# Sorted edge tiles of 127 with the carry in row 128, brought by a transfer in layer 1

**Profile.** The page is one execution under the profiler, slowest core; times in us unless marked ns, Lnnn a source line. Parts: engine busy times, 40 slices in busy tenths (PEclk is TensorE's granted clock), DMA queues, the critical chain, the costliest instruction groups (busy, mean ns, idle before and its releaser), DMA issues.

```text
span 2071.5 us, 35415 instructions
## 1 busy us (share of the span) xinstructions
PE 1426.2 (69%) x8172; PEld 1109.6 (54%) x8172; DVE 1468.3 (71%) x4838; ACT 1092.3 (53%) x2973; POOL 1119.0 (54%) x1051
## 2 busy tenths in 40 slices
PE   7777488888888888865555513333333379999998
PEld 3566366666666666654434313333333357777776
DVE  8777768888888888846556545555555458888887
ACT  0667357777776767733333311111111159999998
POOL 2366554444444444337777677777777633333332
PEclk9888689999998989975555556666666789999999
DMA  4577333333333333311111123333333346555563
GB/s 122 236 302 281 126 121 121 121 121 120 120 122 119 121 121 121 101 43 44 44 45 43 42 56 60 58 60 58 55 59 60 75 140 201 199 202 199 198 203 125
DMA packets 134719, 246.68 MB, mean 119 GB/s; under 512 B 33639, under 2 KB 47721, under 8 KB 131734
## 3 DMA queue, kind: packets, MB, share of 16 engines
q1 hardware_dynamic: 94678, 195.17, 27.4%
q0 software_dynamic: 40000, 51.04, 12.1%
HBM read 118.15 MB, written 123.17 MB: 116 GB/s over the span
## 4 chain that ended last, share of the span: by engine, by line
PE 37%; issue 20%; POOL 17%; DVE 14%; DMA 6%; ACT 4%; POOLq 1%; DVEq 0%; ACTq 0%; SPq 0%
PE pb L1544 8%; PE pb L1537 8%; POOL xs_room L795 5%; DMA meta_tab<-row_stage,move_idx 4%; POOL x_tab L752 4%; POOL agg_tab L809 4%; PE pb L1405 4%; PE pb L1518 3%; PE pb L1430 3%; PE pb L1530 2%; DVE a_stat L915 2%; POOL g L742 2%; PE pb L1423 2%; PE pb L1328 2%; POOL meta_tab L668 2%
## 5 line engine op out<-in xcount | busy, mean ns | idle before, releaser
L695 POOL DMA_INDIRECT xin<-in_x_dram,slots_a x200 | 208.1, 1041 | 281.6 <-issue 256.9
L1518 PE MATMUL pb<-hot,same 128*128 128x128 f32 x800 | 148.9, 371 | 286.2 <-DVE hot L1255 254.9
L1518 PEld LDWEIGHTS pb<-hot,same 128*128 128x128 f32 x800 | 144.4, 284 | 290.4 <-issue 290.4
L795 POOL DMA_INDIRECT xs_room<-x_tab,slots_d x200 | 196.1, 981 | 63.0 <-issue 61.2
L1544 PE MATMUL pb<-w2m,hid_room 128*128 128x128 f32 x1568 | 191.2, 275 | 0.8 <-DVE ar L1291 0.8
L1537 PE MATMUL pb<-agg,w1m 128*128 128x512 f32 x392 | 188.2, 603 | 1.3 <-ACT agg L1824 1.3
L1544 PEld LDWEIGHTS pb<-w2m,hid_room 128*128 128x128 f32 x1568 | 182.9, 192 | 1.5 <-DVE ar L1291 1.0
L809 POOL DMA_INDIRECT agg_tab<-xs_room,e_rows x100 | 157.7, 1577 | 37.8 <-issue 29.9
L1812 ACT COPY xs_room<-pb 128x512 f32<-128x512 f32 x25 | 14.7, 586 | 306.1 <-PE pb L1518 306.1
L668 POOL DMA_INDIRECT meta_tab<-row_stage,move_idx x100 | 100.5, 1005 | 125.8 <-DVE move_idx L952 60.7
L1600 ACT ACTIVATE ar<-ar,a_bias,a_rstd 128x128 f32<-128x128 f32 x392 | 161.1, 485 | 0.0
(11 more groups left out here) (226 smaller groups left out, 3837.7 us busy)
## 6 DMA issues: line engine op xcount, KB each, us to landing
g_tab<-same SPq DMA_DIRECT2D x23, 1105.0 KB
agg_tab<-same SPq DMA_DIRECT2D x29, 872.0 KB
ax<-in_x_dram SPq DMA_DIRECT2D x98, 256.0 KB, 3.0
x_tab<-ar SPq DMA_DIRECT2D x98, 256.0 KB, 2.1
ar<-agg_tab SPq DMA_DIRECT2D x98, 256.0 KB, 2.9
out_dram<-xin SPq DMA_DIRECT2D x98, 256.0 KB, 2.4
ax<-x_tab SPq DMA_DIRECT2D x50, 256.0 KB, 2.7
ae<-x_tab SPq DMA_DIRECT2D x48, 256.0 KB, 2.7
```

Source lines behind the costliest of these rows:

```text
L695: gp.indirect_dma_start(out=rows[:, k, j], out_offset=None, in_=x, in_offset=bass.IndirectOffsetOnAxis(ap=slots_a[:, k, j, c:c + 1], axis= ...
L795: gp.indirect_dma_start(out=rows[:, k, j], out_offset=None, in_=x1_tab, in_offset=bass.IndirectOffsetOnAxis(ap=slots_d[:, k, j, c:c + 1], ...
L1518: last = te.matmul(pb[k][0:P, j * D:(j + 1) * D], same4[:, k, i, j * P:(j + 1) * P], msg2[:, 0, i, 0:D], start=(i == 0), stop=(i == U - 1))
```

**Old kernel.**

- time, median of 3 runs: 2070.92 us (2068.85 to 2075.27)
- the profiled execution's time / span: 2073.21 us / 2071.5 us
- busy PE / DVE / ACT / POOL over the span: 69% / 71% / 53% / 54%
- 100 us inside layer 1 (from 500 to 600 us): busy PE / DVE / ACT / POOL: 86.21 / 84.69 / 70.32 / 47.68 us
- the same 100 us: granted PE clock, DMA share: 0.93, 0.39
- from 100 to 250 us (`places`): busy PE / DVE / ACT / POOL: 100.38 / 108.37 / 92.89 / 88.89 us

**Computes.**

```python
def gat_layer(x, W, a, src, dst, n_nodes, concat):
    h = x @ W
    f = h.shape[-1]
    s_src = h @ a[:f]
    s_dst = h @ a[f:]
    score = s_src[src] + s_dst[dst]
    edge_e = jnp.exp(-jax.nn.leaky_relu(score, ALPHA))
    rowsum = jax.ops.segment_sum(edge_e, src, num_segments=n_nodes)
    msg = jax.ops.segment_sum(edge_e[:, None] * h[dst], src, num_segments=n_nodes)
    h_prime = msg / (rowsum[:, None] + EPS)
    return jax.nn.elu(h_prime) if concat else h_prime
...
heads = [gat_layer(x, W1[i], a1[i], src, dst, N, True) for i in range(W1.shape[0])]
x_ = jnp.concatenate(heads, axis=1)
h = gat_layer(x_, W2, a2, src, dst, N, False)
h = jnp.where((deg == 0.0)[:, None], x, h)
return jax.nn.elu(h)
...
x = _layernorm(x + _L0_gnn_ref(...))
x = _layernorm(x + _L1_gnn_ref(...))   # cosine mask, segment_sum over dst, two-layer network
```

**Patch.** A tile holds 127 edges; partition 127 of layer 1's messages holds the sum of the tile before (of its last row), which a DMA of SP copies there from `agg` (`carry_on`). `same` gets a 128th row whose key is that of the tile before. The second product and, in layer 1, the matrix `carry` are gone. Layer 2 keeps its products with `carry`. The number of tiles (100) and turns (25) stays. A division by 127 takes the place of a shift in `places`. In `layer1` the steps of PE, DVE, ACT and SP stand in another order.

```diff
+    EDGES = P - 1
...
+            def carry_on(turn, j):
+                sp.wait_ge(agg_ready, turn * U + (j + 1))
+                sp.dma_start(msg[EDGES:P, j % 2], agg[EDGES - 1:EDGES, (j - 1) % U]).then_inc(carried, 16)
...
             def layer1(turn, k, use):                      # SP
...
+                if more:
+                    keep(turn + 1, k, use)
+                carry_on(turn, 2)
+                if more:
+                    kept(turn + 1)
+                chunk(0)
+                carry_on(turn, 3)
+                chunk(1)
+                if more:
+                    carry_on(turn + 1, 0)
+                chunk(2)
+                if more:
+                    carry_on(turn + 1, 1)
+                chunk(3)
...
-                v.tensor_scalar(tile_i[:], pos_i[:], 7, None, ALU.logical_shift_right)
-                v.tensor_scalar(pos128[:], pos_i[:], float(TS), None, ALU.mult).then_inc(pos_step, 1)
-                dve.wait_ge(pos_step, turn + 1)
+                v.tensor_scalar(pos128[:], pos[:], float(TS), None, ALU.mult)
+                v.tensor_scalar(tile_of[:], pos[:], -float(EDGES // 2), 1.0 / EDGES, ALU.add, ALU.mult).then_inc(pos_step, 1)
+                dve.wait_ge(pos_step, turn * 3 + 1)
+
+                v.tensor_scalar(tile_of[:], tile_of[:], float(3 * 2 ** 22), None, ALU.add).then_inc(pos_step, 1)
+                dve.wait_ge(pos_step, turn * 3 + 2)
+                v.tensor_scalar(tile_of[:], tile_of[:], -float(3 * 2 ** 22), 1.0 - EDGES * TS, ALU.add, ALU.mult).then_inc(pos_step, 1)
+                dve.wait_ge(pos_step, turn * 3 + 3)
...
-            def same_keys(turn, w, count):
+            def same_keys(turn, w, count, carried_too):
...
+                if not carried_too:
+                    v.tensor_tensor(same_of[w], rows, own, ALU.is_equal).then_inc(same_ready, 1)
+                    return
                 v.tensor_tensor(same_of[w], rows, own, ALU.is_equal)
                 v.scalar_tensor_tensor(carry_of[w], rows, not_last[:], prior, ALU.add, ALU.is_equal).then_inc(same_ready, 1)
...
             def layer1(turn, k, use):                      # DVE, the end of a turn
...
                 if more:
                     scores_of(turn + 1)
+                    same_keys(turn + 1, 0, turn + 2, False)
                 moments(2)
+                if more:
+                    message(turn + 1, 0)
+                elu(turn, 3)
+                if more:
+                    message(turn + 1, 1)
                 sums(3)
-                elu(turn, 3)
                 parts(3)
-                if more:
-                    same_keys(turn + 1, 0, turn + 2)
                 moments(3)
                 if more:
-                    message(turn + 1, 0)
-                    message(turn + 1, 1)
                     mean(turn + 1, 0)
...
             def add_up(turn, j):                           # PE
...
                 pe.wait_ge(agg_ready, turn * U + (j + 1))
+                pe.wait_ge(carried, turn * (16 * U) + (16 * j + 16))
                 for side in range(2):
-                    o = pb[6 + side][0:P, 0:HALF]
-                    te.matmul(o, same[:, j], halves(msg[:, j % 2])[:, side], start=True, stop=False)
-                    last = te.matmul(o, carry[:, j], halves(agg[:, (j - 1) % U])[:, side], start=False, stop=True)
+                    last = te.matmul(pb[6 + side][0:P, 0:HALF], same[:, j], halves(msg[:, j % 2])[:, side], start=True, stop=True)
```

More of the change, by code:

```diff
@@ L131, in build_gnn @@
         base = sb("base", [HH, 2])
-        pos_i = sb("pos_i", [P, U], I32)
-        tile_i = sb("tile_i", [P, U], I32)
+        pos = sb("pos", [P, U])
         pos128 = sb("pos128", [P, U])
+        tile_of = sb("tile_of", [P, U])
         move_idx = sb("move_idx", [P, 2, U], I32)
@@ L253, in build_gnn @@
         xs_free = sem("xs_free")
+        carried = sem("carried")
         x_turned = sem("x_turned")
@@ L296, in build_gnn @@
         h2 = sb("h2", [P, U, D])
+        own_key, prior_key = h2[:, 0], h2[:, 1]
         hex2 = sb("hex2", [P, U, D])
@@ L510, in _ @@
                 sp.wait_ge(moved[j], 16 * TURNS)
-            sp.dma_start(meta_in[:], meta_tab.rearrange("(p t) c -> p t c", t=TS)[:, 0:T]).then_inc(meta_loaded, 16)
+            sp.wait_ge(consts_ready, 2)
+            sp.dma_start(meta_in[0:EDGES], meta_tab.rearrange("(p t) c -> p t c", t=TS)[0:EDGES, 0:T]).then_inc(meta_loaded, 16)
             def keep(turn, k, use):
@@ L515, in keep @@
                 sp.dma_start(xs_all[:, ds(turn * (U * D), U * D)], xs[:, k].rearrange(flat)).then_inc(xs_kept, 16)
-                sp.wait_ge(xs_kept, turn * 16 + 16)
-                sp.sem_inc(xs_free, 1)
             def next_a(group, i):
@@ L528, in store_a, with kept @@
                 sp.dma_start(rows_of(x1_tab, chunk_of(group, i)), ar[:, w, i].rearrange(flat)).then_inc(a_stored[w][i], 16)
+            def carry_on(turn, j):
+                sp.wait_ge(agg_ready, turn * U + (j + 1))
+                sp.dma_start(msg[EDGES:P, j % 2], agg[EDGES - 1:EDGES, (j - 1) % U]).then_inc(carried, 16)
+            def kept(turn):
+                sp.wait_ge(xs_kept, turn * 16 + 16)
+                sp.sem_inc(xs_free, 1)
             def layer1_first(turn, k, use):
+                carry_on(0, 0)
                 keep(0, 0, 0)
@@ L533, in layer1_first, with chunk @@
                     next_a(1, i)
+                kept(0)
+                carry_on(0, 1)
             def layer1(turn, k, use):
                 w = 0 if k is None else 1 - k
-                if k is not None:
-                    keep(turn + 1, k, use)
[L539 to L542, removed]
+                more = k is not None
+                def chunk(i):
+                    if i < chunks_of(turn):
+                        store_a(turn, w, i)
+                        if more and (not isinstance(turn, int) or (turn + 2 < TURNS and i < chunks_of(turn + 2))):
+                            next_a(turn + 2, i)
+                if more:
+                    keep(turn + 1, k, use)
+                carry_on(turn, 2)
[10 more added lines that the diff above has]
+                chunk(3)
             ahead_to_chunks(sp, layer1_first, layer1)
@@ L639, in _ @@
             gp.affine_select(out=shift[:], in_=ones[0:P, 0:P], compare_op=ALU.is_equal, fill=0.0, base=-1,
-                            pattern=[[-1, P]], channel_multiplier=1)
-            gp.affine_select(out=wrap[:], in_=ones[0:P, 0:P], compare_op=ALU.is_equal, fill=0.0, base=P - 1,
+                            pattern=[[-1, P]], channel_multiplier=1).then_inc(pool_step, 1)
+            pool.wait_ge(pool_step, 3)
+            gp.affine_select(out=shift[:], in_=shift[:], compare_op=ALU.not_equal, fill=0.0, base=-(EDGES - 1),
+                            pattern=[[1, P]], channel_multiplier=0).then_inc(pool_step, 1)
+            pool.wait_ge(pool_step, 4)
+            gp.affine_select(out=shift[:], in_=shift[:], compare_op=ALU.not_equal, fill=1.0, base=-2 * EDGES,
+                            pattern=[[1, P]], channel_multiplier=1)
+            gp.affine_select(out=own_key, in_=ident[:], compare_op=ALU.not_equal, fill=0.0, base=-2 * EDGES,
+                            pattern=[[1, P]], channel_multiplier=1)
+            gp.affine_select(out=prior_key, in_=ones[0:P, 0:P], compare_op=ALU.is_equal, fill=0.0, base=EDGES - P * (EDGES - 1),
                             pattern=[[-1, P]], channel_multiplier=P)
-            gp.affine_select(out=pick_last[:], in_=ones[0:P, 0:P], compare_op=ALU.is_equal, fill=0.0, base=-(P - 1),
+            gp.memset(meta_in[:], 0)
+            gp.affine_select(out=wrap[:], in_=ones[0:P, 0:P], compare_op=ALU.is_equal, fill=0.0, base=EDGES - 1,
+                            pattern=[[-1, P]], channel_multiplier=P)
+            gp.affine_select(out=pick_last[:], in_=ones[0:P, 0:P], compare_op=ALU.is_equal, fill=0.0, base=-(EDGES - 1),
                             pattern=[[0, P]], channel_multiplier=1)
@@ L648, in _ @@
             pool.wait_ge(zero_ready, 1)
-            gp.affine_select(out=not_last[:], in_=zero[:, 0:1], compare_op=ALU.is_equal, fill=-4.0 * N, base=-(P - 1),
+            gp.affine_select(out=not_last[:], in_=zero[:, 0:1], compare_op=ALU.is_equal, fill=-4.0 * N, base=-(EDGES - 1),
                             pattern=[[0, 1]], channel_multiplier=1)
@@ L945, in places @@
                 dve.wait_ge(ranks_done, turn * U + (U + 2))
-                v.tensor_tensor(pos_i[:], found[:, :, 0], found[:, :, 1], ALU.add).then_inc(found_kept, 1)
+                v.tensor_tensor(pos[:], found[:, :, 0], found[:, :, 1], ALU.add).then_inc(found_kept, 1)
                 dve.wait_ge(found_kept, turn + 2)
-                v.tensor_scalar(tile_i[:], pos_i[:], 7, None, ALU.logical_shift_right)
-                v.tensor_scalar(pos128[:], pos_i[:], float(TS), None, ALU.mult).then_inc(pos_step, 1)
-                dve.wait_ge(pos_step, turn + 1)
```

(70 more changed lines are left out.)

**Forecast.** DVE's list was taken to bound layer 1's turn: at best 0.74 + 2.22 = 2.96 us, less 0.7, gives 2.3 us a turn, 57 us in all; with 5 us taken back in the sort, 2019 us (1990 to 2056).

**Outcome.** The kernel now needs 0.62% more time.

The changed kernel takes 2081.59 us (median of 12 runs, 2076.21 to 2106.87); the kernel before took 2071.8 us beside it. The ratio is 1.0062, 95% interval [1.0035, 1.009]: slower by 0.6%. The profiled executions have spans of 2071.5 us before and 2078.8 us after, 7.3 us apart.

A forecast was written before the change was run, and what follows sets the result against it.

The forecast's parts named there:

- the 2.22 us: Layer 1, turn's end: DVE's wait for the next turn's first tile sum; writing messages earlier should fill most of it.
- DVE's list sets the turn: Layer 1: DVE and PE both busy about 85%, but DVE's timeline is gapless except for 2.22 us at the turn's end.
- 57 us: Layer 1's whole predicted gain, 2.3 us a turn, after 0.7 us a turn lost to the longer chain.
- The carry's transfer: Layer 1, tile to tile: one product, two copies and a transfer, some 4.3 us a link, 17 us for four tiles.
- a loss of 0.7 us a turn: Layer 1: counted against the gain for the longer chain, with about 1 us of slack a link and chunks in the queue.
- the forecast's strongest way to the slower side: Layer 1: carries land 4 us after issue behind chunks, chain 26 us a turn, kernel near 2095 us; chance of slower 0.13.
- The 4.8 us a turn of PE: Layer 1: half of PE's sums taken off, 9.6 us in two turns.
- DVE's comparison for the carry matrix: Layer 1: the comparison that makes the carry matrix comes off DVE, 0.74 us a turn.
- mostly slack: Layer 1: PE's saved 4.8 us a turn were, as such, expected to be mostly slack afterwards.
- The sort: Two more dependent DVE steps ahead of the moves, which POOL awaits for 60.7 us of its idle time; 5 us lost.

**Why the prediction was wrong.**

It forecast 2019 us (1990 to 2056); the kernel takes 2081.59 us, 0.6% more than before.

**The main cause.** The new order of PE's list puts the sum of a turn's tile 3 behind the next turn's scores. The scores wait for a copy that ACT makes only after its norms, so ACT, PE and DVE work largely one after the other for some 8 us of a turn of 26 us: ACT idles 3.43 us, DVE 2.08 us and PE 1.25 and 1.76 us. With that one step put ahead of the scores again, and all else of the change kept, the kernel took 2024.45 us, 0.9794 of the kernel before [0.977, 0.9818]; layer 1 fell from 666.1 to 611.9 us, and DVE's waits for tiles' sums in the whole run from 49.7 to 3.2 us. With the changed orders alone, on the kernel before, it took 2109.46 us, 1.02 [1.0183, 1.0217]. So the loss is in the order, and it hides a gain of 2%.

**The step that failed** was this one: the messages are written earlier, which "should fill most of the 2.22 us" that DVE waited at tile 0. That wait did vanish. But for what the turned lists do, the prediction looked only at DVE's steps and at tile 0. The same edit moved tile 3's sum behind the scores, and a wait of 2.08 us came up ahead of DVE's mean of tile 3. Summed over 300 to 850 us, DVE's waits that the trace names came to 73.2 us before (55.0 + 15.0 + 2.9 + 0.3) and 82.3 us after (38.1 + 26.7 + 12.4 + 3.3 + 1.8); with tile 3's sum put ahead they are 40.5 us (15.6 + 12.3 + 7.0 + 3.2 + 1.6 + 0.8).

The premise behind that step, that DVE's list sets the turn, is borne out: with tile 3's sum put ahead, DVE was busy for 90.7 of the 100 us from 500 to 600 us, against 83.2 us in the changed kernel, and layer 1 was 51 us shorter than in the kernel before, where the prediction had counted 57 us. The list was not gapless but for the turn's end, though: DVE also waited some 0.7 us a turn for ACT's exponents (the 15.0 us above).

**The carry's transfer.** The prediction counted 4.3 us from one tile's sum to the next (sum, copies, transfer) and a loss of 0.7 us a turn (17.5 us) from late transfers. The first was sized well: in one turn tile 0's sum started at 585.15 us, the transfer was issued at 586.90 us and tile 1's sum started at 589.40 us, 4.25 us in all. The loss is far smaller: PE waited 2.8 us in all 25 turns, and with the transfers sent to an unused tile the kernel took 2083.73 us, no less. Nor did the forecast's strongest way to the slower side, carries held up behind 256 KB chunks, happen. The transfer's latency hides only in the changed lists, which put more of PE's work between two sums: with the transfer and the lists of PE, ACT and DVE as before, PE waited 64.4 us for it, and the kernel took 2078.25 us, 1.0049 [1.0026, 1.0073]. So in the lists of the kernel before the transfer pays nothing; whether the changed lists with tile 3's sum put ahead would also gain with both products kept was not run, and how the 2% divides between the transfer and the lists is open.

**What came off.** The 4.8 us a turn of PE were right (121.0 us in the kernel before, none after), and DVE's comparison for the carry matrix, 0.74 us a turn, is gone as well. PE's busy share in layer 1 fell from 86 to 74% without a gain in time, as the prediction's "mostly slack" would have it. They were not all slack in the changed lists, where tile 3's sum lies on the chain: with both products and that comparison kept, the same lists took 2109.46 us against 2081.59 us.

**The sort.** 5 us were to be lost to two more steps of DVE ahead of the moves; 4.5 us were lost ahead of layer 1, for another reason, so that the two sizes agree is luck. In the kernel before, the 60.7 us that POOL awaits DVE's index are one single wait at the start of the sort, and DVE itself stood idle for POOL ahead of that index in 19 of 25 turns (30.0 us). DVE wrote the last index at 232.4 us after and 234.9 us before: the sort was not slower. The loss is in the load of the sorted list, which has 127 rows now. The kernel before, and then the changed one (timeline):

```profile
244.98 0.33 SPq L511 DMA_DIRECT2D meta_in<-meta_tab  x1
246.87 0.27 DVE L979 TENSOR_SCALAR meta_i<-meta_in 128x200 int32<-128x200 int32 x1 [6.71 <-DMA meta_in<-meta_tab]
```

```profile
243.11 0.24 SPq L515 DMA_DIRECT2D meta_in<-meta_tab  x1
249.83 0.26 DVE L1026 TENSOR_SCALAR meta_i<-meta_in 128x200 int32<-128x200 int32 x1 [12.29 <-DMA meta_in<-meta_tab]
```

From issue to the first use 1.89 us for 128 rows, 6.72 us for 127. That is 4.8 us more; the steps that turn the list into keys and indices, up to the first copy of `slots_a`, grew from 2.49 to 4.07 us, 1.6 us more; the sort's earlier end gave back 1.9 us. 4.8 + 1.6 - 1.9 = 4.5 us.

**What to carry to other kernels.**

When a diff turns round the lists of several engines, follow each step that moved later and ask what its new predecessor waits for: one sum behind one blocked step cost some 55 us here (1.0062 against 0.9794 of the kernel before), more than all the rest of the change was worth. A transfer in place of a product pays only if its latency fits between two uses; judge it in the order in which it will run. Move a row count off 128 with care wherever a transfer is on the path.

**What the runs showed of the hardware.**

- A load of 127 rows of 800 bytes took 6.72 us from issue to first use, one of 128 rows 1.89 us; two more kernels with 127 rows show 6.46 and 6.40 us, and another with 128 rows 2.02 us (242.78 to 244.80). The Trainium skill, page "DMA: Bandwidth & Descriptors", section "Why a DMA increments its semaphore by 16 and not by 1", says that such a transfer is split over the largest number of engines up to 16 that divides the row count, and names 127 partitions as going to one; the measured times fit that, though the number of engines was not read here. The mean busy share of the 16 DMA engines fits too: 0.05 over the long load (243.1 to 249.8), which is 0.8 of one engine, and 0.19 over the short one (244.9 to 246.9).
- A transfer of one 2 KB row from one partition to another took 2.5 us from issue to the start of PE's sum that waited for it in the changed kernel (586.90 to 589.40), and 1.9 and 2.4 us with the transfer and the lists of the kernel before (571.47 to 573.38, 589.25 to 591.61), much as the 2.1 us of a 256 KB store to landing.
- With the transfer and the lists of the kernel before, PE waited 1.89 us for a transfer and was busy for 0.49 us of the 2.30 us up to its end; in the 8 us behind that the granted clock was 0.50 (the 1.2 GHz level), though PE was then busy for 3.62 of 3.70 and 4.30 of 4.30 us. A tile's sum, a projection and the scores took 2.10, 1.94 and 3.53 us there, against 1.04, 1.13 and 1.95 us in the changed kernel where its clock was 1.00: 3.45 us more, beside the wait itself. This turn is among the worse; over the whole run a product of the scores took 290 ns on average, against 264 ns.
